# Slot embeddings loaded already transposed, their inverse norms applied to the logits on GpSimd

### What does this kernel compute?

```python
x = x + xattn(layernorm(x), ctx, ctx, ...)   # 512 queries, 8192 keys, D = 512
x = x + attn(layernorm(x), W_attn, W_proj)   # 16 heads of 32, decay
x = x + ffn(layernorm(x), ...)               # soft mixture of 8 experts, 256 slots each

def rmsnorm(x, gamma):
    n = norm(x, axis=-1); return x / max(n, 1e-12) * SCALE * gamma
# ffn:
xn = rmsnorm(x, norm_gamma)
sn = rmsnorm(slot_embeds, slot_norm_gamma)          # 2048 slots x 512
logits = einsum('bnd,esd->bnes', xn, sn)            # 512 x 2048
dispatch = softmax(logits, axis=1); combine = softmax(logits, over all slots)
slots = einsum('bnd,bnes->besd', xn, dispatch)
out = experts(slots), weighted by combine
```

### What does the change do?

The embeddings come from memory a second time, transposed on the host (`slot_stream`), in four pieces of 512 slots; they are split to f16 unscaled, two ScalarE passes and one GpSimd subtraction per piece, during the value chunks. The rows are still loaded, for the squares, in eight pieces into a smaller buffer. The 2048 inverse norms are stored to memory and loaded back as a row on every partition, and GpSimd multiplies each logits tile by its part of that row; the maxima wait for that, TensorE's next tile for the copy alone. All 16 `sn` turns with their high and low parts go, and the scaling of the rows.

```diff
 TURNS = ([("x", t, 4 + t) for t in range(QT)]
-         + [("sn", 0, 0), ("sn", 1, 1), ("sn", 2, 2)]
          + [("o", 0, 3), ("o", 1, 0), ("o", 2, 1), ("o", 3, 2)]
-         + [("hn", 0, 3), ("hn", 1, 0), ("sn", 3, 1), ("sn", 4, 2)]
-         + [("hn", 2, 3), ("hn", 3, 0), ("sn", 5, 1), ("sn", 6, 2)]
-         + [("sn", 7, 0), ("sn", 8, 1), ("sn", 9, 2)]
-         + [("y", 0, 3), ("y", 1, 0), ("y", 2, 1), ("y", 3, 2), ("sn", 10, 3), ("sn", 11, 1)]
-         + [("xn", 0, 0), ("xn", 1, 1), ("sn", 12, 3), ("sn", 13, 2), ("sn", 14, 3), ("sn", 15, 2)]
-         + [("xn", 2, 4), ("xn", 3, 5)])
+         + [("hn", 0, 3), ("hn", 1, 0), ("hn", 2, 1), ("hn", 3, 2)]
+         + [("y", 0, 3), ("y", 1, 0), ("y", 2, 1), ("y", 3, 2)]
+         + [("xn", 0, 0), ("xn", 1, 1), ("xn", 2, 4), ("xn", 3, 5)])
 TURN_AT = {(what, t): n for n, (what, t, _) in enumerate(TURNS)}
...
-        se_nat = view(S, 4, 16, F32, ST, 512)
+        embeds_raw = [view(S, 4 + 4 * i, 4, F32, DC, 512) for i in range(MC)]
+        slot_scale = view(S, 8, 4, F32, M)
+        se_nat = view(S, 20, 4, F32, 2, 2, 512)
...
                     i = n - N_VAL - 6
                     sp.wait_ge(p_lo, i + 2)
                     sp.wait_ge(sum_kept, 1 + (i + 2) * CT)
-                    sp.dma_start(se_nat[:, 4 * i:4 * i + 4, :],
-                                 slot_embeds[4 * P * i:4 * P * (i + 1), :].rearrange("(t p) d -> p t d", p=P)
-                                 ).then_inc(se_loaded[i], 16)
+                    sp.dma_start(embeds_raw[i].rearrange("p c n -> p (c n)"), slot_stream[i]).then_inc(embeds_loaded[i], 16)
+                if n >= N_VAL + 8:
+
+                    i = n - N_VAL - 8
+                    sp.wait_ge(p_lo, 6)
+                    sp.wait_ge(sum_kept, 1 + 6 * CT)
+                    if i >= 2:
...
+            sp.wait_ge(sq_inverted, 1)
+            sp.dma_start(norm_rows, sq_rec[:, :]).then_inc(scale_stored, 16)
...
+            sp.wait_ge(scale_stored, 16)
+            sp.dma_start(slot_scale, norm_rows.rearrange("p t -> (p t)").partition_broadcast(P)).then_inc(scale_loaded, 16)
...
+                if tile % CT == CT - 1 and tile // CT in SPLIT_AT:
+
+                    i = SPLIT_AT.index(tile // CT)
+                    cols = slice(512 * i, 512 * (i + 1))
+                    pool.wait_ge(p_lo, 10)
+                    pool.wait_ge(embeds_scaled, i + 1)
+                    pool.wait_ge(embeds_hi, i + 1)
+                    nc.gpsimd.tensor_tensor(snT[1][:, :, cols], embeds_raw[i], snT[0][:, :, cols],
...
+            pool.wait_ge(scale_loaded, 16)
+            for n, (q, mc) in enumerate(LOGITS):
+                pool.wait_ge(logit_copied, n + 1)
+                nc.gpsimd.tensor_tensor(L[:, mc, q, :], L[:, mc, q, :], slot_scale[:, 512 * mc:512 * (mc + 1)],
+                                        ALU.mult).then_inc(logit_kept, 1)
...
-            n_squares = [0]
-
-            def slot_squares(tiles):
-                for t in tiles:
-                    if n_squares[0]:
-
-                        act.wait_ge(squares_ready, n_squares[0])
-                    nc.scalar.activation(square_out, se_nat[:, t, :], ACT.Square,
-                                         accum_out=sq_sum[:, t:t + 1]).then_inc(squares_ready, 1)
-                    n_squares[0] += 1
+            def slot_squares(i):
+                act.wait_ge(se_loaded[i % 2], 16 * (i // 2 + 1))
+                for t in range(2):
+                    nc.scalar.activation(se_nat[:, i % 2, t, :], se_nat[:, i % 2, t, :], ACT.Square,
+                                         accum_out=sq_sum[:, 2 * i + t:2 * i + t + 1]).then_inc(squares_ready, 1)
+
+            def split_embeds(i):
+                act.wait_ge(embeds_loaded[i], 16)
+                if i == 0:
+
+                    act.wait_ge(p_lo, 8)
+                    act.wait_ge(sum_kept, 1 + 8 * CT)
+                nc.scalar.activation(snT[0][:, :, 512 * i:512 * (i + 1)], embeds_raw[i], ACT.Copy,
+                                     scale=UP).then_inc(embeds_hi, 1)
+                act.wait_ge(embeds_hi, i + 1)
+                nc.scalar.activation(embeds_raw[i], embeds_raw[i], ACT.Copy, scale=UP).then_inc(embeds_scaled, 1)
 
             def exponentials(j):
                 act.wait_ge(shifted, j + 1)
                 s = S[:, CT * j:CT * (j + 1), :]
                 nc.scalar.activation(s, s, ACT.Exp, bias=exp_up[:, 0:1], scale=DOWN / D ** 0.5).then_inc(exp_done, 1)
 
-            def scale_slots(tiles):
-
-                act.wait_ge(sq_inverted, 1)
-                for t in tiles:
-                    nc.scalar.activation(se_nat[:, t, :], se_nat[:, t, :], ACT.Copy,
-                                         scale=sq_rec[:, t:t + 1]).then_inc(sn_ready, 1)
-
-            SCALED = {13: range(0, 5), 14: range(5, 10), 15: range(10, ST)}
             for j in range(1, KC):
                 if j >= 2:
                     act.wait_ge(exp_done, j + 1)
 
                     act.wait_ge(products, products_after(N_VAL + j - 2))
                     nc.scalar.activation(pp[j % 2][0], S[:, CT * j:CT * (j + 1), :], ACT.Copy).then_inc(p_hi, 1)
-                if j in SCALED:
-                    scale_slots(SCALED[j])
-                if 8 <= j < 12:
-                    act.wait_ge(se_loaded[j - 8], 16)
-                    slot_squares(range(4 * (j - 8), 4 * (j - 7)))
+                if j >= 9:
+                    slot_squares(j - 9)
                 hi_part(N_VAL + j + 1)
                 if j + 1 < KC:
                     exponentials(j + 1)
-                if j == 11:
-                    act.wait_ge(squares_ready, ST)
-                    nc.scalar.activation(sq_root[:, :], sq_sum[:, :], ACT.Sqrt).then_inc(sn_root, 1)
-
-
-            for t in range(3):
-                turn_hi("sn", t, snT[0])
...
+            act.wait_ge(squares_ready, ST)
+            nc.scalar.activation(sq_root[:, :], sq_sum[:, :], ACT.Sqrt).then_inc(sn_root, 1)
...
-                    nc.scalar.activation(L[:, mc, q, :], psum[:, n % 2, :], ACT.Copy, scale=DOWN).then_inc(logit_kept, 1)
+                    nc.scalar.activation(L[:, mc, q, :], psum[:, n % 2, :], ACT.Copy, scale=DOWN).then_inc(logit_copied, 1)
...
+            dve.wait_ge(sn_root, 1)
+            link(nc.vector.tensor_scalar(sq_root[:, :], sq_root[:, :], 1e-12, D ** -0.5, ALU.max, ALU.mult))
+            nc.vector.reciprocal(sq_rec[:, :], sq_root[:, :]).then_inc(sq_inverted, 1)
...
-                    wait_turned("sn", QT * mc + QT - 1)
+                    pe.wait_ge(embeds_lo, mc + 1)
                     wait_turned("xn", q)
                     if n >= 2:
-                        pe.wait_ge(logit_kept, n - 1)
+                        pe.wait_ge(logit_copied, n - 1)
...
+            "slot_stream": np.stack([cut(a["L0_ffn_slot_embeds"].reshape(M, D)[512 * i:512 * (i + 1), turn].T, 512)
+                                     for i in range(MC)]),
```

More of the change, by code:

```diff
@@ L119, in program @@
 def program(nc, x, x_own, ctx_stream, square_stream, first_stream, second_stream, lens, xattn_b, gamma,
-            slot_gamma, slot_embeds, b1, b2, consts, out):
+            slot_gamma, slot_embeds, slot_stream, b1, b2, consts, norm_rows, out):
     with ExitStack() as ctx:
@@ L196, in program @@
         x_nat = view(A, 12, 4, F32, QT, 512)
-        square_out = view(A, 12, 1, F32, 512)
         qk = [[view(A, 4 * w + 2 * i, 2, F16, DC, NQ) for i in range(2)] for w in range(2)]
@@ L271, in program @@
         sq_inverted = sem("sq_inverted")
-        sn_ready = sem("sn_ready")
+        scale_stored = sem("scale_stored")
+        scale_loaded = sem("scale_loaded")
+        embeds_loaded = [sem(f"embeds_loaded{i}") for i in range(MC)]
+        embeds_scaled = sem("embeds_scaled")
+        embeds_hi = sem("embeds_hi")
+        embeds_lo = sem("embeds_lo")
         turned = sem("turned")
@@ L304, in program @@
         slot_gamma_loaded = sem("slot_gamma_loaded")
-        se_loaded = [sem(f"se_loaded{i}") for i in range(4)]
+        se_loaded = [sem(f"se_loaded{i}") for i in range(2)]
         proj_kept = sem("proj_kept")
@@ L324, in program @@
         logit_mm = sem("logit_mm")
+        logit_copied = sem("logit_copied")
         logit_kept = sem("logit_kept")
@@ L392, in program @@
         LAST_CHUNK = CT * (KC - 1)
+        SPLIT_AT = [11, 12, 13, 14]
         PIECES = [(keys, cols) for cols in HALF for keys in (slice(0, 1), slice(1, 2), slice(2, CT))]
@@ L416, in _ @@
             x_rows = x.rearrange("(t p) d -> p t d", p=P)
+            slot_rows = slot_embeds.rearrange("(p t) d -> p t d", p=P)
             def load(n):
@@ L469, in _ @@
                     sp.wait_ge(sum_kept, 1 + (i + 2) * CT)
-                    sp.dma_start(se_nat[:, 4 * i:4 * i + 4, :],
-                                 slot_embeds[4 * P * i:4 * P * (i + 1), :].rearrange("(t p) d -> p t d", p=P)
-                                 ).then_inc(se_loaded[i], 16)
```

(71 more changed lines are left out.)

### Where does the old version spend its time?

The page is one execution under the profiler, slowest core; times in us unless marked ns, Lnnn a source line. Parts: engine busy times, 40 slices in busy tenths (PEclk is TensorE's granted clock), DMA queues, the critical chain, the costliest instruction groups (busy, mean ns, idle before and its releaser), DMA issues.

```text
span 820.1 us, 13055 instructions; the slowest of 8 cores (816.9 to 820.1 us)
## 1 busy us (share of the span) xinstructions
PE 790.3 (96%) x5410; PEld 500.6 (61%) x5410; DVE 604.1 (74%) x688; ACT 465.6 (57%) x648; POOL 197.2 (24%) x94
## 2 busy tenths in 40 slices
PE   7999999999999989999988799999999999999997
PEld 5544444474444434457466655555688888888885
DVE  5977777788877887677599898988676746665662
ACT  3211111136556778736499745667486867686772
POOL 0000000003999986820067500004220000000000
PEclk9999999999999999999999999999999999999999
DMA  6422222222656222242720000001274476447610
GB/s 178 171 102 103 103 103 103 103 103 63 201 201 214 77 93 102 103 133 82 182 100 2 2 2 1 1 1 52 103 230 147 151 244 225 139 152 257 204 55 14
DMA packets 18059, 94.34 MB, mean 115 GB/s; under 512 B 2384, under 2 KB 2896, under 8 KB 8272
## 3 DMA queue, kind: packets, MB, share of 16 engines
q1 hardware_dynamic: 18000, 93.50, 34.4%
HBM read 89.04 MB, written 0.26 MB: 109 GB/s over the span
## 4 chain that ended last, share of the span: by engine, by line
PE 77%; DVE 9%; ACT 8%; issue 4%; SPq 1%; DMA 1%; DVEq 0%; ACTq 0%
PE psum L1508 23%; PE psum L1510 23%; PE psum L1509 23%; ACT A L710 2%; ACT S L636 1%; ACT A L651 1%; SPq L489 1%; PE psum L1746 1%; PE psum L1533 1%; DVE A L1203 1%; DVE S L1109 1%; PE psum L1947 1%; DVE S L1129 1%; PE psum L1833 1%; PE psum L1851 1%
## 5 line engine op out<-in xcount | busy, mean ns | idle before, releaser
L562 ACT ACTIVATE whi<-raw 128x2048 f16<-128x2048 f32 x52 | 99.1, 1906 | 178.1 <-PE psum L1510 148.1
L527 POOL TENSOR_TENSOR run_sum<-run_sum,S 128x512 f32<-128x512 f32 x64 | 127.8, 1997 | 215.3 <-DVE A L1070 197.3
L921 DVE SCALAR_TENSOR_TENSOR wlo<-raw,whi 128x2048 f16<-128x2048 f32 x50 | 120.8, 2416 | 45.3 <-ACT whi L562 45.3
L1508 PE MATMUL psum<-whi,A 128*128 128x512 f16 x288 | 109.2, 379 | 4.3 <-DVE A L1114 3.1
L1510 PE MATMUL psum<-whi,A 128*128 128x512 f16 x288 | 109.1, 379 | 0.0
L1509 PE MATMUL psum<-wlo,A 128*128 128x512 f16 x288 | 109.1, 379 | 0.0
L1508 PE MATMUL psum<-A,whi 128*128 128x512 f16 (+1 forms) x288 | 102.4, 355 | 0.3 <-DVE A L950 0.3
L1509 PE MATMUL psum<-A,whi 128*128 128x512 f16 (+1 forms) x288 | 102.3, 355 | 0.0
L1510 PE MATMUL psum<-A,wlo 128*128 128x512 f16 (+1 forms) x288 | 102.3, 355 | 0.0
L1508 PE MATMUL psum<-S,whi 128*128 128x256 f16 (+1 forms) x304 | 84.6, 278 | 1.0 <-DVE S L950 1.0
L1508 PE MATMUL psum<-S,A 128*128 128x256 f16 (+1 forms) x416 | 83.5, 236 | 1.4 <-POOL A L540 1.0
(11 more groups left out here) (201 smaller groups left out, 1540.9 us busy)
## 6 DMA issues: line engine op xcount, KB each, us to landing
raw<-in_ctx_stream SPq DMA_DIRECT2D x31, 1024.0 KB, 5.7
raw<-in_first_stream SPq DMA_DIRECT2D x16, 1024.0 KB, 10.1
A<-in_first_stream SPq DMA_DIRECT2D x16, 1024.0 KB, 15.9
S<-in_second_stream SPq DMA_DIRECT2D x8, 1024.0 KB, 6.7
raw<-in_square_stream SPq DMA_DIRECT2D x5, 1024.0 KB, 5.7
S<-in_slot_embeds SPq DMA_DIRECT2D x4, 1024.0 KB, 9.6
S<-A SPq DMA_DIRECT2D x32, 128.0 KB, 2.3
A<-in_x SPq DMA_DIRECT2D x4, 256.0 KB, 6.8
```

Source lines behind the costliest of these rows:

```text
L527: nc.gpsimd.tensor_tensor(run_sum[:, :], run_sum[:, :], S[:, tile, :], ALU.add).then_inc(sum_kept, 1)
L562: nc.scalar.activation(flat(w[u][0]), raw[u], ACT.Copy, scale=1.0 if n == N_WQ else UP).then_inc(split_hi, 1)
L921: nc.vector.scalar_tensor_tensor(flat(w[u][1]), raw[u], UP, flat(w[u][0]), ALU.mult, ALU.subtract).then_inc(split_lo, 1)
L1508: nc.tensor.matmul(out_, lhs[0], rhs[0], start=start, stop=False)
```

### How fast was the old version?

| what | before |
|---|---|
| time, median of 3 (us) | 821.87 |
| the profiled execution's own time (us) | 821.89 |
| its span, slowest core (us) | 820.1 |
| TensorE, VectorE, ScalarE, GpSimd busy (us) | 790.3, 604.1, 465.6, 197.2 |
| granted TensorE clock, mean of the cores | 0.995 to 1.000 |
| 64 GpSimd sums of 128x512 float32, mean (ns) | 1997 |
| 1 GpSimd subtraction of 128x2048 to f16 (ns) | 4074 |
| value chunks, from the trace (us) | about 203 to 354 |
| logits, from the trace (us) | about 487 to 535 |

### What happened to the run time?

The kernel now needs 3.1% more time.

The changed kernel takes 847.1 us, the kernel before 821.8 us, both as means: the ratio is 1.031, with a 95% interval of 1.029 to 1.033. It is slower by 3.1%, above the predicted range of 817 to 836 us.

A forecast was written before the change was run, and what follows sets the result against it. It took TensorE as busy in nearly every slice, with a ScalarE-VectorE loop behind it that the splits push over the period. Sum: 821.9 + 11 (chunks) - 2 (table loads) - 7 (turns) + 3 (logits) = 827 us, range 817 to 836.

The forecast's parts named there:

- The direction, slower: Whole kernel: 827 us against 821.9; chance of within 2% 0.80, slower by over 2% 0.16, faster by over 2% 0.04.
- the mechanism of the loop: Late value chunks: two ScalarE passes, about 1.91 us each, between exponential and copy lengthen the ScalarE-VectorE loop from 9.2 to 13.0 us.
- the price of VectorE's low part in that loop: Late value chunks: low part taken at 3.04 us within a 13.0 us loop, 2.7 over the period; four chunks lose about 11.
- two table loads: Late value chunks: the two table loads that leave these chunks give back about 2 us.
- may lengthen VectorE's parts further: Late value chunks: GpSimd's four low parts, about 4 us each, may slow VectorE's parts; no size given for the slowing.
- The turns: Before output projection and near token normalisation: 16 embedding turns leave TensorE, and VectorE low parts leave the chain; gain 7 us.
- 3 were forecast: Logits: a GpSimd pass per tile before its maxima adds latency, plus a slower VectorE; a loss of about 3 us.
- the 2.0 that was assumed: Logits: each tile takes a GpSimd pass of about 2.0 us before its maxima, with tiles coming slower than that.
- The way to the other side: Value chunks: if VectorE's low part and shift start early enough to hide the splits, the turns win, at 815 us.

### Why the prediction fell short

The forecast was 827 us, 817 to 836; the changed kernel took 847.1. The main cause: in four value chunks the two new ScalarE passes (3.85 us) lie in a loop through ScalarE and VectorE, and in three of them VectorE's low part, which closes that loop, waited for GpSimd's new subtraction and took 6.0 instead of 2.3 us. The loop, start to start, is 1.91 (exponential) + 1.93 + 1.81 (the two splits) + 1.93 (copy) + 5.91 (low part) + 2.32 (shift) = 15.8 us, against a period of 10.35 us at which TensorE had been busy throughout. The four chunks lost 19.9 of the 24.8 us that the slowest cores differ by, and the stretch from there to the turns 2.6 more. With the subtractions alone moved away, the stretch with the four splits took 51.8 instead of 62.4 us; with the splits alone moved behind the copy, 45.4; with both moved (and the logits' multiplication left out, which acts later), 43.9, where it had been 42.5. The subtractions' place thus cost 10.6 us, and of what was left at their absence, 9.3 us, all but 1.4 went with the splits' place; moving the splits alone does more, 17.0 us, since it also parts the subtraction from the low part in all chunks but one.

- **The direction, slower, was right, and so was the mechanism of the loop.** That two passes of 1.9 us would stand in the loop held: they took 1.89 and 1.91 us.
- **The step that failed is the price of VectorE's low part in that loop.** The prediction took 3.04 us from the kernel before, made the loop 13.0 us and its loss about 11, less 2 for two table loads. It said that GpSimd's subtractions "may lengthen VectorE's parts further" and put no number to it. The number is 3.7 us in each of three chunks above the pass's own 2.3. That the two could meet was there to be seen: both engines start from the same exponential. In the changed kernel GpSimd's four sums took 5.31 us (7.3 to 7.6 in the kernel before, with VectorE's low part among them) and ScalarE's splits and copy 5.6, and the subtraction and the low part follow at once, 0.22 us apart. It is the overlap of the two starts, and not a mean over the stretch, that had to be priced. With the subtractions gone the low part was 2.29 us and the period 12.1 us, even below the predicted 13.0; that the stretch then lost 9.3 us, where 11 less 2 had been forecast, is partly luck, as its first period was 15.0 us and the others 12.1 to 12.6.
- **Why VectorE stands.** The low part reads two operands from memory on the chip, the shift one from there and one from PSUM; only the first is slowed. The trace shows it: the low part ended 2.15 us after the subtraction did, and the shift stayed at 2.28 us. The Trainium skill, "SBUF — State Buffer", section "Who interferes with whom", says that a VectorE instruction with two SBUF inputs contends with a GpSimd instruction that reads SBUF, that the port pair they share is an exclusive lock, and that the order of issue decides which of them blocks. The trace agrees: the subtraction started 0.22 us ahead, and it was the low part that stood.
- **The turns were worth less than forecast.** The prediction counted 7 us for taking 16 embedding turns out; the stretches with turns became shorter by 2.7 and 1.7 us, 4.4 in all. TensorE's waits in these two stretches grew from 2.3 to 2.9 and from 4.6 to 6.6 us, 2.6 in all, which with the 4.4 makes up the 7: that much of the turns had only filled waits.
- **The logits lost 7.2 us, where 3 were forecast.** A GpSimd multiplication takes 1.26 us or more, 1.39 on the mean, below the 2.0 that was assumed, and the tiles do come more slowly than that. But the maximum over the first 512 slots' turned tile began 4.7 us after the copy of the eighth logits tile, 2.1 before, and TensorE's matmuls that spread that maximum stand in its order ahead of the next tiles: it stood 2.5 us there and 2.4 us at a later turn of the maxima, where the one such wait of the kernel before was 0.8. That is 4.1 of the 7.2 us; the rest, about 3 us by subtraction, fits what the matmuls right behind the two waits lost at the lower clock (the last rows of this text), though no run parts the two. With the multiplication left out the stretch from the first logits tile to the last combine weight took 101.1 us again, so the multiplication accounts for the whole loss.
- **The way to the other side was named and did not come about by itself.** The prediction said that the time would be 815 us "if VectorE's low part and shift started early enough" to hide the splits. That needs an order in which the splits come behind the copy. With the splits there, the subtractions moved behind the value chunks and the multiplication left out, cores took 819.3 to 823.0 us, where the kernel before took 816.2 to 820.1: no faster, because the subtractions then held up the layer norm for 6.6 us.

### What carries over to other kernels?

Before work is put into an engine's idle time, write down the loop that passes through that engine and add the work at the very place where it is issued: ScalarE's exponential, copy and context split of a late chunk came to 5.8 of its 10.35 us, and with GpSimd out of the way, four times the same two passes cost 9.3 us ahead of the copy and 1.4 us behind it. For GpSimd, count its work as VectorE's too wherever the two can start together: the same four subtractions cost 10.6 us beside the probabilities' low part, 5.2 us of late sums when the chunks ran near full speed, and 6.6 us beside the layer norm. A pass between a producer and a reduction that TensorE waits for in its order is latency on TensorE's path even where its engine keeps up: GpSimd passes of 1.39 us on the mean cost 7.2 us in the logits.

### What did the hardware show that was not expected?

VectorE's normalising pass, which reads only one tile from memory on the chip (beside a mean and a factor for each row), waits for GpSimd as well: with the subtractions moved beside the layer norm two passes took 6.50 us, without them 1.00 us. The Trainium skill's "SBUF — State Buffer", section "Who interferes with whom", lists `tensor_scalar` among the operations that can take both port pairs, under conditions on their operands, and so contend; the two figures agree.

TensorE's granted clock fell with its waits. The rows of one late value chunk before and after, and of the stretch right behind the last of the four chunks (stretch, length, busy times of the five engines, granted clock, DMA share, GB/s):

```profile
303.40:315.40 12.00, 11.92 (x56) 5.23 (x55) 9.01 (x7) 8.49 (x6) 7.49 (x5) 1.00 0.25 89
```

```profile
296.20:312.00 15.80, 9.32 (x39) 3.83 (x38) 10.39 (x4) 10.54 (x9) 9.10 (x5) 0.81 0.34 119
```

```profile
343.60:356.60 13.00, 13.00 (x54) 5.59 (x53) 7.29 (x4) 6.97 (x8) 10.63 (x5) 0.88 0.41 139
```

The 0.81 of this chunk is a mean of two levels: 1.00 (2.4 GHz) up to 304 us and 0.50 (1.2 GHz) from 306 to 312, after TensorE had stopped at 303.4; it stood 6.48 us in all. In the loop this costs nothing of its own, as TensorE is not what sets the period. Behind the loop it does: after the last wait there, 3.61 us, TensorE was busy throughout, and its first twelve matmuls took 5.07 us, from 341.57 to 346.64, where at the upper level one follows the other in 0.22 us. That is 2.5 us more, an estimate from these rows, and near the 2.6 us that the stretch up to the turns lost.

```profile
341.57 0.59 PE L1508 MATMUL psum<-whi,A 128*128 128x512 f16 x1 [3.61 <-DVE A L1130]
341.95 0.63 PE L1509 MATMUL psum<-wlo,A 128*128 128x512 f16 x1
...
346.64 0.47 PE L1508 MATMUL psum<-whi,A 128*128 128x512 f16 x1
346.95 0.38 PE L1509 MATMUL psum<-wlo,A 128*128 128x512 f16 x1
347.17 0.38 PE L1510 MATMUL psum<-whi,A 128*128 128x512 f16 x1
```

In the logits it adds to the wait: right after TensorE had stood 2.5 us for the maxima, eight transposing matmuls took 2.08 us, where before they took 1.16, and the next tile's first matmuls 0.63 instead of 0.38 us each (the kernel before first, then the changed one).

```profile
511.50 1.16 PE L1516 MATMUL psum<-cst,col 128*128 128x128 f32 x8
512.50 0.38 PE L1508 MATMUL psum<-S 128*128 128x512 f16 x1
```

```profile
528.65 0.38 PE L1510 MATMUL psum<-S 128*128 128x512 f16 x1
531.52 2.08 PE L1516 MATMUL psum<-cst,col 128*128 128x128 f32 x8 [2.50 <-DVE col L1335]
533.39 0.63 PE L1508 MATMUL psum<-S 128*128 128x512 f16 x1
```
